# Tile order in the rear heads, a re-cut inverse root, moved gelu tables and first loads, fewer zero products

### What is the reference?

```python
x = x + local_and_latent_attention(layernorm(x))    # 16 heads of 8, window 128
x = x + moe(layernorm(x))                           # 8 experts, top 2
x = x + state_space(layernorm(x))
x = x + two_layers(layernorm(x))                    # below, depth 2, 8 heads of 64, window 64

def _layer(x, ...):
    h = shift_token(x)
    q, k, v = to_heads(h @ wqkv)
    q = l2norm(q) * qs                              # l2norm(t) = t / max(norm(t), 1e-12)
    k = l2norm(k) * ksc
    q, k = rotary_xpos(q, k)
    x = x + local_attention(q, k, v) @ wo
    h = layernorm(shift_token(x)) * lg + lb
    a, g = split(h @ w1 + b1)
    return x + (a * gelu(g)) @ w2 + b2
```

### What was edited?

Queries and keys of the rear go in tile order (query and key of tile 0, then of tile 1), and scores of windows 0 and 1 wait for two units, not four. The inverse norm is computed with ten small operations per pair of units in three groups with places of their own, not twelve threaded between larger ones; the scaling is one instruction a unit, not two; the sum of squares ("squared") stands apart from "parts". The load of the gelu table has places of its own, ahead of the columns of parts 0, 2 and 3. The first constants and query and key weights are issued by SyncE between the halves of x, not by ScalarE beside them. The first attention has no products of zeros between its pairs (15 before), the warm-up 9, not 11, and the rear parts 20, not 44. The places of all engines are new.

```diff
-WARM_UP = 11
-ZEROS_IN_PAIR = [1, 0, 0, 0, 0, 0, 2, 2, 0, 0, 0, 2, 0, 1, 0, 0, 0, 0, 0, 0, 1, 0, 2, 1, 1, 2, 0, 0, 0, 0, 0, 0]
-ZEROS_IN_LAYER = [[0, 1, 0, 1, 0, 1, 3, 2], [0, 3, 2, 1, 0, 0, 1, 0], [0, 1, 3, 2, 3, 1, 3, 3], [2, 1, 1, 2, 0, 1, 3, 3]]
+SEED, FIRST_STEP, FIRST_SCALE = 0x5f1ffff9, 2.38924456, 0.703952253
+WARM_UP = 9
+ZEROS_IN_FRONT = [0] * 6
+ZEROS_IN_PAIR = [0] * N_PAIRS
+ZEROS_IN_LAYER = [[0, 0, 1, 0, 3, 1, 2, 1], [0, 0, 0, 0, 0, 1, 0, 0], [0, 1, 0, 0, 0, 1, 2, 1], [0, 0, 0, 0, 1, 0, 2, 3]]
...
 ACT_AT = {
-    "f_cols": [[156], [189], [200], [216]],
-    "gelu": [[157], [191], [203], [217]],
+    "gelu_table": [[218], [153], [202], [221]],
+    "f_cols": [[157], [190], [203], [219]],
+    "gelu": [[158], [193], [206], [220]],
...
 PE_AT = {
-    "turned": [[203, 204, 208, 210], [256, 258, 260, 261], [273, 278, 282, 283], [319, 322, 323, 324]],
-    "scores": [[214, 216, 219, 221], [262, 266, 267, 268], [285, 287, 289, 291], [326, 328, 329, 331]],
+    "turned": [[208, 209, 221, 222], [259, 260, 266, 269], [278, 283, 290, 292], [319, 327, 328, 333]],
+    "scores": [[213, 218, 225, 227], [264, 265, 273, 274], [287, 289, 295, 297], [330, 332, 334, 336]],
...
 DVE_AT = {
-    "parts": [[140, 141, 142, 146], [181, 182, 184, 186], [191, 192, 194, 197], [228, 230, 232, 234]],
-    "normed": [[148, 149, 153, 155], [187, 188, 189, 190], [201, 202, 207, 208], [235, 236, 237, 238]],
+    "squared": [[140, 144, 149, 156], [193, 194, 199, 201], [214, 215, 230, 233], [261, 262, 268, 269]],
+    "parts": [[141, 142, 147, 154], [191, 192, 198, 208], [210, 212, 223, 224], [258, 259, 274, 276]],
+    "inverse": [[146, 148, 151, 158, 159, 161], [195, 197, 202, 203, 205, 207], [217, 218, 219, 234, 235,
+        237], [263, 264, 265, 271, 272, 273]],
+    "normed": [[152, 153, 166, 167], [204, 206, 209, 213], [226, 229, 238, 242], [267, 275, 277, 279]],
...
             sp.dma_start(x_in[:, 0:TT], x_rows[0]).then_inc(x_loaded[0], 16)
+            sp.dma_start(packs["first"][:], io["first"]).then_inc(loaded["first"], 16)
+            sp.dma_start(qk_w, io["qk_w"]).then_inc(heads_loaded, 16)
             sp.dma_start(x_in[:, TT:NT], x_rows[1]).then_inc(x_loaded[1], 16)
...
-            act.dma_start(packs["first"][:], io["first"]).then_inc(loaded["first"], 16)
-            act.dma_start(qk_w, io["qk_w"]).then_inc(loaded["first"], 16)
...
             def turned_out(j, u):
-                i, t = u // 2, 2 * (j % 2) + u % 2
+                i, t = u % 2, 2 * (j % 2) + u // 2
...
             def scores(j, i):
+                if i % 2 == 0:
+                    pe.wait_ge(d["qt_ready"], at(j, "qt_ready", 2 + i))
                 if i == 0:
-                    pe.wait_ge(d["qt_ready"], at(j, "qt_ready", UNITS))
                     pe.wait_ge(masks_ready, 1)
+                if i < 2:
+                    pe.wait_ge(d["parts"], at(j, "parts", 3 + i))
+                    pe.wait_ge(d["sq"], at(j, "sq", 3 + i))
...
+            def inverse_norms(j, k, m):
+                c = slice(16 * k, 16 * k + 16)
+                square, bits, seed, first, a, b = (nw[:, i, c] for i in range(6))
+                if m == 0:
+                    dve.wait_ge(d["squared"], at(j, "squared", 2 * k + 2))
+                    need(mark(V.tensor_scalar(square, ss[:, c], 1e-24, None, ALU.max)))
+                    need(mark(V.tensor_scalar(bits.bitcast(I32), square.bitcast(I32), 1, None, ALU.logical_shift_right)))
+                    root[k] = mark(V.tensor_scalar(seed.bitcast(I32), bits.bitcast(I32), -1.0, float(SEED), ALU.mult, ALU.add))
+                elif m == 1:
+                    need(root[k])
+                    need(mark(V.tensor_tensor(a, seed, seed, ALU.mult)))
+                    need(mark(V.scalar_tensor_tensor(b, a, -1.0, square, ALU.mult, ALU.mult)))
+                    root[k] = mark(V.scalar_tensor_tensor(first, b, FIRST_STEP, seed, ALU.add, ALU.mult))
+                else:
+                    need(root[k])
+                    need(mark(V.tensor_tensor(a, first, first, ALU.mult)))
+                    need(mark(V.scalar_tensor_tensor(b, a, FIRST_SCALE ** 2, square, ALU.mult, ALU.mult)))
+                    need(mark(V.scalar_tensor_tensor(a, b, -10.0 / 3.0, b, ALU.add, ALU.mult)))
+                    V.scalar_tensor_tensor(inv[:, c], a, 5.0, first, ALU.add, ALU.mult).then_inc(d["inverse"], 1)
...
-                for a in (0, 4):
-                    last = V.tensor_tensor(q[:, a:a + 4], q[:, a:a + 4], nw[:, 1, 8 * u + a:8 * u + a + 4].unsqueeze(2)
-                                           .to_broadcast([P, 4, W]), ALU.mult)
+                V.scalar_tensor_tensor(q, q, 0.375 * FIRST_SCALE, inv[:, 8 * u:8 * u + 8].unsqueeze(2)
+                                       .to_broadcast([P, 8, W]), ALU.mult, ALU.mult).then_inc(d["normed"], 1)
```

More of the change, by code:

```diff
@@ L79 @@
 POOL_AT = {
[L80 to L85, removed]
+    "deviation0": [0, 2],
+    "scale0": [1],
+    "turn": [3, 4, 5, 6, 7, 8, 9, 12, 24],
+    "weights0": [10, 11, 13, 14, 16, 17, 18, 19, 20, 23, 25, 26, 28, 29, 34, 35],
+    "resid": [15],
+    "gate_rem": [21],
     "zeros": [22],
-    "deviation1": [[27], [48]],
@@ L92 @@
-    "s_dev": [[66], [94]],
-    "skip": [[72], [97]],
+    "rope": [51, 54, 61, 72],
+    "s_dev": [[64], [93]],
+    "skip": [[67], [97]],
     "y_dev": [[75], [98]],
[L95 to L98, removed]
+    "rot": [[80, 81, 85, 89], [101, 102, 103, 104], [105, 106, 109, 111], [119, 122, 123, 124]],
@@ L99 @@
+    "weights": [[92, 94, 95, 96], [107, 108, 110, 112], [113, 115, 116, 117], [125, 126, 127, 128]],
+    "f_dev": [[99], [114], [121], [130]],
+    "bias": [[100], [118], [120], [129]],
 }
 ACT_AT = {
-    "wqk": [0, 5],
-    "xt0": [1, 7],
-    "low": [2, 3, 4, 6, 8, 9, 10, 11, 12, 13, 14, 15, 16, 17, 18, 19],
+    "wqk": [0, 2],
+    "xt0": [1, 8],
+    "low": [3, 4, 5, 6, 7, 9, 10, 11, 12, 13, 14, 15, 16, 17, 18, 19],
     "rqt": [20],
[3 rows of a table removed]
[3 rows of a table added]
     "lat_exp": [29],
     "lat_t": [33],
-    "loc": [[41], [54], [70], [85]],
+    "loc": [[42], [53], [69], [86]],
@@ L122 @@
[L122 to L125, removed]
-    "f_cols": [[156], [189], [200], [216]],
-    "gelu": [[157], [191], [203], [217]],
+    "gate": [[61], [91]],
+    "mixed": [[65], [94]],
@@ new lines @@
+    "xt": [[70], [102]],
+    "tanh": [[73, 74, 76, 77, 82, 84, 85, 87, 88, 89, 90, 92, 93, 95, 96, 97, 98, 99, 100, 101, 103, 104,
+        105, 106], [107, 108, 110, 111, 112, 113, 114, 115, 117, 118, 119, 120, 121, 122, 124, 125, 128,
+        129, 131, 133, 137, 139, 140, 141]],
+    "exp8": [[80], [109]],
+    "s_cols": [[116], [149]],
+    "h_cols": [[123], [154], [163], [195]],
+    "square": [[126, 127, 130, 132], [155, 156, 159, 160], [166, 167, 173, 174], [197, 198, 200, 201]],
+    "v_rows": [[134, 135], [161, 162], [169, 178], [199, 205]],
@@ L128 @@
+    "turned": [[136, 138, 143, 144], [164, 165, 168, 171], [181, 182, 185, 186], [204, 207, 208, 210]],
+    "exp": [[142, 145, 147, 148], [170, 172, 175, 179], [184, 187, 189, 191], [209, 211, 213, 215]],
+    "ptw": [[146, 150, 151, 152], [176, 177, 180, 183], [188, 192, 194, 196], [212, 214, 216, 217]],
+    "gelu_table": [[218], [153], [202], [221]],
+    "f_cols": [[157], [190], [203], [219]],
+    "gelu": [[158], [193], [206], [220]],
 }
 PE_AT = {
-    "xt0": [0, 6],
-    "qk0": [1, 2, 3, 4, 7, 8, 9, 11, 12, 13, 14, 15, 16, 17, 18, 19],
@@ L171 @@
-    "f_made": [[239], [292], [317], [347]],
-    "ga": [[240], [295], [318], [348]],
-    "w2": [[245], [300], [344], [349]],
+    "xt0": [0, 8],
+    "zeros0": [1, 4, 11, 24, 25, 26],
+    "qk0": [2, 3, 5, 6, 7, 9, 10, 12, 13, 14, 15, 18, 19, 20, 22, 23],
+    "v0": [16, 17],
+    "scores0": [21, 27, 28, 32, 33, 34, 36, 37, 38, 43, 45, 46, 50, 51, 52, 57, 58, 61, 62, 65, 68, 69, 74,
+        75, 78, 79, 82, 87, 88, 96, 97, 102],
+    "rq": [29],
+    "lat_rows": [30],
+    "lat_scores": [31],
@@ new lines @@
+    "turned0": [35, 39, 41, 47, 49, 56, 60, 64, 70, 73, 77, 80, 84, 92, 103, 108],
+    "values0": [40, 44, 53, 54, 59, 63, 67, 71, 76, 81, 89, 90, 98, 99, 112, 113],
+    "lat_t": [42],
+    "lat_out": [48],
+    "lat_back": [55],
+    "remote": [66],
+    "loc_back": [[72], [117]],
+    "mixed": [[83], [128]],
+    "proj": [[85], [130]],
+    "turn_back": [86],
+    "xt": [[91], [139]],
+    "logits": [[93], [147]],
+    "made": [[94, 95, 100, 101, 106, 110, 111, 114, 118, 119, 121, 124, 125, 129, 131, 133, 136, 137, 141,
+        142, 145, 146, 150, 151], [153, 155, 158, 159, 161, 163, 166, 167, 171, 172, 177, 178, 182, 183,
+        186, 188, 193, 194, 197, 204, 206, 211, 216, 217]],
@@ new lines @@
+    "down": [[104, 105, 107, 109, 115, 116, 120, 122, 123, 126, 127, 132, 134, 135, 138, 140, 143, 144, 148,
+        149, 152, 154, 156, 157], [160, 162, 164, 165, 168, 169, 174, 175, 179, 181, 184, 185, 191, 192,
+        198, 200, 207, 210, 214, 215, 219, 220, 223, 224]],
+    "s_made": [[170], [228]],
```

(84 more changed lines are left out.)

140 lines of the change are left out of this document (30 added, 110 removed), and 6 rows, old and new, of the table ACT_AT.

### Where does the old version spend its time?

How to read it: one execution, slowest core, us unless ns; L and a number is a source line. 1 busy time by engine, 2 the same in 40 slices (tenths; PEclk the granted TensorE clock), 3 DMA queues, 4 the chain that set the end, 5 groups by cost and what they waited for, 6 DMA issues and landing times. The chain is left out here.

```text
span 298.0 us, 5278 instructions; the slowest of 8 cores (288.4 to 298.0 us)
## 1 busy us (share of the span) xinstructions
PE 257.2 (86%) x1743; PEld 187.2 (63%) x1743; DVE 205.3 (69%) x617; ACT 156.3 (52%) x448; POOL 150.1 (50%) x243
## 2 busy tenths in 40 slices
PE   5888899988999999999978988888669998868774
PEld 1655485644778888889646866554447775337553
DVE  2597954789572976875899656899986636973432
ACT  1664554752456354544455571845574783396423
POOL 3799382697237558598544571521523514412230
PEclk9797555795589999999999999999999999999998
DMA  7999700000000000000001000003010000030001
GB/s 169 309 335 333 247 0 0 2 2 0 0 3 1 2 0 1 2 0 0 3 1 35 2 0 2 1 0 70 2 36 2 1 2 0 1 70 3 0 3 35
DMA packets 3516, 12.52 MB, mean 42 GB/s; under 512 B 416, under 2 KB 1696, under 8 KB 2848
## 3 DMA queue, kind: packets, MB, share of 16 engines
q1 hardware_dynamic: 3200, 11.83, 13.3%
q10 hardware_dynamic: 288, 0.34, 0.4%
HBM read 10.33 MB, written 0.26 MB: 36 GB/s over the span
## 5 line engine op out<-in xcount | busy, mean ns | idle before, releaser
L679 POOL TENSOR_TENSOR low<-low,wqk 128x256 f32<-128x256 f32 (+1 forms) x48 | 34.6, 730 | 25.0 <-PE ps L1129 13.2
L708 POOL TENSOR_TENSOR qr<-rope_a,rope_b 128x512 f32<-128x512 f32 x16 | 20.9, 1307 | 31.1 <-DVE ss L1832 31.1
L838 ACT ACTIVATE low<-ps 128x256 f32<-128x256 f32 (+1 forms) x48 | 18.4, 383 | 28.2 <-PE ps L1117 20.0
L1634 DVE SCALAR_TENSOR_TENSOR low<-low,ps 128x256 f32<-128x256 f32 (+1 forms) x48 | 19.7, 416 | 18.1 <-ACT wqk L839 17.7
L1116 PE MATMUL ps<-xt,gate_w 128*128 128x256 f32 (+1 forms) x96 | 30.0, 395 | 2.0 <-DVE low L1634 1.9
L715 POOL TENSOR_TENSOR rings<-rings,wmax 128x512 f32<-128x512 f32 x16 | 16.8, 1050 | 27.7 <-DVE wmax L1865 27.7
L601 POOL TENSOR_TENSOR rings<-rings,pack_attention 128x512 f32<-128x512 f32 x16 | 20.3, 1270 | 20.5 <-ACT rings L803 20.2
L1117 PE MATMUL ps<-xt,up_w 128*128 128x256 f32 (+1 forms) x96 | 28.8, 382 | 0.0
L1006 PE MATMUL ps<-any_col,zero_row 128*128 128x512 bf16 x71 | 23.7, 436 | 5.2 <-POOL any_col L574 2.2
L1129 PEld LDWEIGHTS ps<-down_w,low 128*128 128x128 f32 (+1 forms) x192 | 25.8, 191 | 2.6 <-issue 1.0
L1129 PE MATMUL ps<-down_w,low 128*128 128x128 f32 (+1 forms) x192 | 26.8, 276 | 0.0
(11 more groups left out here) (255 smaller groups left out, 614.6 us busy)
## 6 DMA issues: line engine op xcount, KB each, us to landing
pack_layer<-in_layer SPq DMA_DIRECT2D x2, 1557.0 KB, 28.1
down_w<-in_down_w SPq DMA_DIRECT2D x1, 1536.0 KB, 20.3
vte<-vt SPq DMA_DIRECT2D x12, 128.0 KB, 2.4
gate_w<-in_gate_w SPq DMA_DIRECT2D x1, 1408.0 KB, 12.5
up_w<-in_up_w SPq DMA_DIRECT2D x1, 1408.0 KB, 15.9
pack_rear<-in_rear SPq DMA_DIRECT2D x1, 840.0 KB, 21.6
pack_attention<-in_attention SPq DMA_DIRECT2D x1, 690.0 KB, 7.9
qr<-in_rope SPq DMA_DIRECT2D x1, 512.0 KB, 22.6
```

The costliest lines, as they stand in the source:

```text
L679: G.tensor_tensor(hid[0:n, k % 2, :], sil[0:n, k % 2, :], up[0:n, k % 2, :], ALU.mult).then_inc(m_hid, 1)
L708: G.tensor_tensor(qr[:, u, :], rope_a[u % 2][:], rope_b[u % 2][:], ALU.add).then_inc(d["rot"], 1)
L838: A.activation(sil[0:n, k % 2, :], ps[0:n, k % 2, 0:TH], ACT.Tanh, scale=0.5)
L1634: V.scalar_tensor_tensor(sil[0:n, k % 2, :], sil[0:n, k % 2, :], 1.0, ps[0:n, k % 2, 0:TH], ALU.add, ALU.mult).then_inc(m_silu, 1)
```

### How long did it take before?

| | before |
|---|---|
| time of 3 runs, median (lowest to highest) | 299.24 us (295.24 to 307.15) |
| time of the profiled execution | 299.75 us |
| span of its slowest core, core 7, and its mean granted TensorE clock | 298.0 us, 0.910 |
| span and clock of core 5 | 289.5 us, 0.951 |
| span and clock of core 4, the shortest | 288.4 us, 0.940 |
| busy share PE / DVE / ACT / POOL on core 7 | 86% / 69% / 52% / 50% |
| products of zeros (L1006) on core 7 | 71, mean 436 ns |

### What was expected?

Limits: late query and key weights at the start, busy TensorE in first attention, four turned units before scores in the rear. Gains 1.5 + 2 + 4 + 2 + 1 = 10.5 us, less 1.5 for clock, leave 9: 290.2 us (282 to 298).

### Did it help?

The edit saved 5.9% of the run time.

| | before | after |
|---|---|---|
| median of the runs (lowest to highest) | 302.01 us (295.24 to 321.01, 5 runs) | 280.12 us (279.14 to 288.12, 5 runs) |
| ratio of undisturbed runs, 95% interval | | 0.9412 (0.93 to 0.9524) |
| profiled execution: its time, span of its slowest core | 299.75, 298.0 us | 280.12, 278.3 us |
| middle of the eight cores' spans | 292.9 us | 276.7 us |
| slowest core less the middle one | 5.1 us | 1.7 us |

The two before runs that came with the comparison move its median from 299.24 to 302.01 us. The ratio compares only the executions in which no die was disturbed, which are 295.24 and 299.24 us before and 279.14 to 280.12 us after. By it the change is faster by 5.9%. In the profiled executions 19.7 us go from the slowest core's span: 16.2 us from the middle of the cores and 3.4 us from a smaller spread (rounded).

The account below looks back on a forecast made before the run.

Parts of the forecast that it names:

- Start: Kernel start: query and key weights, waiting until 8.11 us, should land before 6.5 us behind x's first half; 1.5 us gained.
- First attention without zero products: First attention, TensorE busy 14.13 of 15 us at half clock: fifteen zero products of 0.44 us go; 2 us gained.
- Clock risk: Front: with fewer zero products more cores may stay at the lower clock level; 1.5 us taken back from the gain.
- Last part, windows 0 and 1 beside tile 1: Last part of the rear: windows 0 and 1 run while tile 1 is prepared; 4 us gained, as VectorE also has norms.
- The three other parts: Rear parts other than the last: they overlap with neighbours and a busy VectorE, so 2 us gained in all.
- Gelu table ahead: Last part: the gelu table load (1.28 us) goes ahead of the columns; about 1 us gained.
- The way to the other side: Slowest core holds half clock from 25 to 80 us, some 5 us more, and in the rear too; 304 us, slower 0.09.

### Why was the prediction right in direction and half right in size?

The forecast was 290.2 us (282 to 298) from 299.24; the kernel took 280.12 us, beside 302.01 for the kernel before. The direction was right; the time lies just under the range (by the ratio, 0.9412 of 299.24 us is 281.6 us, with an interval from 278 to 285 us), and the gain is twice the 9 us forecast.

The main cause is the new order of the rear with the places made for it: heads prepared tile by tile, and the first windows' scores ahead of the second tile, so that TensorE no longer waits for all four units. The rear of a core (from the first transposition of its first part to the core's end) fell from 155.3 to 140.7 us, each the median of eight cores. With the scores put back behind all four units it took 162.1 us, and the middle core 298.4 us instead of 276.7. With the ten-step root, the one-instruction scaling, the fewer zero products and the moved gelu table in the old kernel, but neither the order nor the places, the rear took 156.3 us at best, and the middle core 292.9 us, the same as before.

Root and scaling alone in the old order took the rear from 155.3 to 154.8 us, so they gave 0.5 us there. With the long root and the halved scaling in the new order the rear took 150.8 us, so in the new places the short work of VectorE is worth 10.1 us and the rest 4.5. The order is the part without which nothing is gained, and more than half of what it gives in these places needs the shorter work of VectorE. What isn't shown is the share of the order apart from the places: no run has the old unit order in new places.

Point by point:

- **Start, forecast 1.5 us: 0.4.** The weights were read as arriving at 8.11 us, in the trace of one core. That core was the latest; over the eight the first copy starts between 4.5 and 8.1 us, in the middle at 6.0, and after the change at 5.9. The first half of x is there at 3.0 us instead of 4.2, but the weights come no earlier, and the first small rows of queries and keys start only 0.4 us earlier. The second half of x, now behind the constants, comes at 7.1 instead of 6.2 us.
- **First attention without zero products, 2 us: 0.** The second half's router starts at 110.6 us instead of 110.7. The changed kernel with the old front has a middle core of 276.7 us, the same. The cores spend a middle 37.5 us of the front at half clock, before and after.
- **Clock risk, 1.5 us taken back: it went the other way.** Before, the cores' half-clock time in the front runs from 27 to 51 us, after it from 34 to 38. The forecast was that more cores would stay at the lower level and so lose time; instead the cores became alike. The slowest core no longer stands out: 1.7 us above the middle, not 5.1. The device time is that of the slowest core, so this is worth 3.4 us of span without any core's work being shorter. With the old front put back the spans ran from 273.9 to 282.3 us, after the change from 275.4 to 278.3.
- **Last part, windows 0 and 1 beside tile 1, 4 us: 2.8.** The mechanism was right in part: the scores start before the last scaling, but by 1.9 us only (245.38 to 247.29 us on core 5). The four windows still take 13.8 us behind their first scores, 13.5 before, so the gain is the earlier start.
- **The three other parts, 2 us: 11.7.** This is the step that failed: "the three other parts overlap with neighbours and with a busy VectorE". The overlap did not hide the wait for all four units. VectorE was full there (15.2 to 15.4 of 16 us from 196 to 212 us on every core), and the wait stood on the path behind it: in part 1 the scores came 23.0 us behind their input, after the change 17.5. Core by core part 1 gave 7.4 us, part 0 3.9 and part 2 0.4. (The starts of the middle core give 13.3 us, of which 9.6 in part 1, as two cores took 1.7 and 2.8 us more there before.) Against this the state space part took 10.5 us, not 8.8, a loss of 1.7 us that the forecast did not have.
- **Gelu table ahead, 1 us: 0.** From the last projection to the last output it takes 13.5 us before and after. The load had been hidden behind TensorE's products: before, gelu starts 1.37 us behind the first product (282.25 to 280.88), after it 1.17, and the product on VectorE that needs it starts 2.95 and 2.96 us behind. Core 5, before and after:

```profile
280.88 1.56 PE L1344 MATMUL ps<-up_w,pack_layer 128*128 128x256 f32 x6 [0.66 <-ACT up_w L950]
...
282.25 1.18 ACT L961 ACTIVATE gate_w<-ps,pack_rear 128x256 f32<-128x256 f32 x3
...
283.83 1.26 DVE L1909 SCALAR_TENSOR_TENSOR up_w<-ps,pack_rear,gate_w 128x256 f32<-128x256 f32 x3 [4.10 <-ACT gate_w L961]
```

```profile
266.78 1.56 PE L1365 MATMUL ps<-up_w,pack_layer 128*128 128x256 f32 x6
...
267.95 1.33 ACT L969 ACTIVATE gate_w<-ps,pack_rear 128x256 f32<-128x256 f32 x3 [1.22 <-PE ps L1365]
...
269.74 1.26 DVE L1919 SCALAR_TENSOR_TENSOR up_w<-ps,pack_rear,gate_w 128x256 f32<-128x256 f32 x3 [3.77 <-ACT gate_w L969]
```

- **Luck in the sum.** The terms for the start, the zero products, the gelu table and the clock add up to 3 us in the forecast (1.5 + 2 + 1 - 1.5) and 3.8 us in the result (0.4 + 0 + 0 + 3.4), though no one of them was near.
- **The way to the other side, 304 us by a clock that falls in the rear: it didn't come about here.** The changed kernel's rear stays at 2.4 GHz until its last microseconds. It was a real danger, though. When only the waits of the old zero products were put back, without the products, TensorE stood 4.57 us at one place, 24 to 27 us of the rear ran at 1.2 GHz, and the middle core took 298.8 us. Fewer zero products mattered not by their own time (six in a row take 1.47 us on core 5 before) but by the waits that come with them. In the old order, where nothing could run ahead of those waits, the kernel with 24 fewer had a rear of 155.8 to 159.1 us over its cores against 155.2 to 158.0, with 3 to 14 us of it at half clock instead of 0 to 7: there the feared way began to show.

What stays open: what tile order gives apart from the other new places, and how the loss of the late scores (21.4 us of the rear) divides between the wait itself and the lower clock. For the second there is an estimate only: between the cores of one execution each us more at half clock in the rear came with 0.3 to 0.4 us more time, which would make the clock's share 5 to 7 us for the 17 us at half clock.

### What carries over to other kernels?

Where one engine is full over a stretch, ask which of its results the next stage needs first, and let it start on those; the gain is in that stretch, not at the end where the queue is already short. A filler on TensorE carries the waits of the bank that it writes, and it becomes a barrier as soon as the order around it changes: price the wait, not the product. A part of a change that gives little alone (root and scaling, 0.5 us here) can be worth much beside the part that gives the rest (10.1 us in the new order and places). A time read from one core of eight should be read from all of them, and the median of the eight spans moves by some us from one execution to the next; the length of one stage on each core repeated to 0.1 us wherever the clock was the same, and shows gains that the spans hide.

### What did the runs show of the hardware?

A scaling on VectorE with two inputs in SBUF and a rotation on GpSimd hold each other up. In the kernel before, a half of the scaling takes 0.42 us by itself, but it took 1.49 us where the rotation had started 0.05 us ahead of it (core 0, at 196.43 and 196.38 us), and ended 0.28 us behind the rotation. With the scaling cut in two halves in the new order, the rotation starts during the first half, and the pair takes 1.81 us instead of 0.84. As one instruction of 0.68 us that starts first (core 5, at 242.22 us) the scaling loses nothing, and the rotation takes 1.65 us instead of 1.27. The halves alone cost 7.3 us of the middle core; on every core five of them took over 1 us. The Trainium skill's page "SBUF — State Buffer" says in "Who interferes with whom" that a VectorE instruction with two SBUF inputs contends with a GpSimd instruction that reads SBUF, and that the order of issue decides which one is blocked; this trace agrees in both directions, 1.49 and 1.65 us.

TensorE's clock fell to 1.2 GHz in the rear of nearly every kernel but the changed one: for 0 to 7 us before the change, 17 to 24 us with the late scores, 17 to 27 with the old zero counts, 24 to 27 with their waits alone, 7 to 14 with the long root and halved scaling, 0 to 10 with the halved scaling alone, and not at all in the changed kernel ahead of its last microseconds. With the waits alone put back, TensorE was busy for 6.48 us from 244 to 260 us, and the granted clock was 0.79 there. The Trainium skill's page "TensorE: Matmul & The Clock Gate" puts it, in Part 1, so that "the default state is throttled, and activity releases the throttle"; the rows of the rear agree. In the front of the changed kernel TensorE was busy for 13.70 of 15 us from 35 to 50 us at a clock of 0.50, so what ends a stretch at half clock there isn't shown by these rows. A lost wait can thus cost more than its own length: by an estimate from the cores of one execution, 0.3 to 0.4 us for each us at half clock that it brings (162.0 us of rear with 17.1 us at half clock, 164.2 with 23.9, both with the late scores).
